# Loading 2 MB image and weight blocks in pieces of 4096 bytes instead of rows of 16384

## Chip, cores and metric

The program runs on all 8 cores of one Trainium2 chip, each with its own share of the work and no exchange between them. The time is that of the slowest core, in microseconds on the device. Each core has the engines PE (matmuls), DVE (vector), ACT (scalar), POOL (GpSimd) and SP, which only issues transfers here, and 16 DMA engines that carry every transfer. SP and ACT have a transfer queue each: queue 1 is SP's, queue 10 is ACT's.

## Reference

Two residual blocks over x of shape 16 x 512 x 64 x 64 (float32), each behind a group normalisation. The first builds a 7 x 7 filter for every image and channel out of the image itself and convolves with it, the second multiplies in the frequency domain.

```
x = x + L0(gn(x)):
    key     = softmax over pixels of (K_w . x + K_b)             # 49 logits for each pixel
    filters = x . key                                            # 512 x 49 for each image
    filters = conv1_w . relu(layernorm(conv0_w . filters + b)) + b
    out     = depthwise 7 x 7 convolution of x with filters
x = x + L1(gn(x)):
    x_ft = fft2(x)
    out  = first 64 and last 64 channels of x_ft, each times its weights (64 x 64 for each frequency)
    out  = real(ifft2(out, zero for the channels between))
```

## The kernel before

A core holds four images; it makes the filters of all four, and its part of the convolution of each. Four parts follow one another. In `prepare` the images come one at a time as 2 MB blocks, 128 rows (one for each partition) of 4096 float32, into the five slots of the buffer `xt`, four blocks for an image. For each image DVE takes statistics of the blocks, PE makes logits and gathers the 49 taps, ACT scales them (`taps_n`, by `rsum`), PE and ACT take them through two dense layers, POOL writes them as bands, SP stores these to HBM (`band`) and reads them back spread out (`bands`). `forward` transforms the images to frequencies, `mix` multiplies with one 2 MB weight block for each of the 33 frequencies kx, and `backward` transforms back.

The convolution is cut into 64 steps that lie between the other work of the first three parts, in an order fixed by tables. A step needs an image piece (`xs`, 315 KB, loaded by SP four steps ahead) and bands. POOL sets the rims of the piece and expands the bands to `ws`, ACT copies `xs` to shift it, ACT or DVE shifts it again, PE multiplies to `conv_ps`, ACT evacuates to `stage`, SP stores to `y_blk` or `y_rest`. Every engine works in the order of its program, so an ACT copy that waits for POOL holds what stands behind it on ACT.

Once the images are done, the slots of `xt` are a ring of five weight blocks. In `mix` ACT asks for the weights of kx + 5 right after it has copied the product of kx out of PSUM, so that a block is asked for five frequencies ahead. Per pair of frequencies PE runs two sets of 128 small products (`m_ps`), two sets of turns (`u_ps`, `t_ps`), the inverse transform (`c_ps`) and one or two convolution steps.

The 2 MB blocks are issued in two places. `load_x` brings image blocks: five from SP at the start (four of image 0, one of image 1), the other eleven from ACT during `prepare`. `load_weights` brings weights: 31 from ACT, two from SP in `forward`. Two more loads of the convolved blocks and two stores of the result, 2 MB each and from ACT, are issued elsewhere.

Of the kernel before, what the change touches and what calls it, by code (L numbers as in the profile page):

```python
# [59 lines left out]
GSTEPS = BLOCK_STEPS  # L60
GPAIRS = GSTEPS * PAIRQ
BR = 3
XR, WR, ST = 4, 4, 3
RIM_OPS = 3
EDGE = 2 * KBLK + 2
# [90 lines left out]
WRING = 5  # L156
# [5 lines left out]
class Conv:  # L162


    def __init__(self, nc, ctx, x_steps, band, y_blk, y_rest):
        def sb(name, shape):
            return ctx.enter_context(nc.sbuf_tensor(name, shape, F32))

        def sem(name):
            return ctx.enter_context(nc.semaphore(name))  # L170

        self.nc, self.x_steps, self.band, self.y_blk, self.y_rest = nc, x_steps, band, y_blk, y_rest
        self.xs = sb("xs", [P, XR, PAIRQ, ERUN])
        self.bands = sb("bands", [P, BR, GPAIRS, WIN])
        self.ws = sb("ws", [P, WR, PAIRQ, 2, PCH, WIN // 2])
# [12 lines left out]
        self.pad_stored = sem("pad_stored")  # L188
        self.bands_in = [sem(f"bands_in{i}") for i in range(BR)]
        self.edged = sem("edged")  # L190
# [33 lines left out]
    def load_bands(self, sp, g):  # L224
# [3 lines left out]
        sp.wait_ge(self.band_stored, 16 * TPAIRS * (img + 1))  # L228
        if g >= BR:
            sp.wait_ge(self.expanded, 2 * GSTEPS * (g - BR + 1))  # L230
        first = self.band[img, pair * WIN:(pair + 1) * WIN]
        src = bass.AP(first.tensor, first.offset, [[PAIRN * WIN, BROWS], [JW, EROWS], [1, GPAIRS * WIN]])
        sp.dma_start(self.bands[:, g % BR].rearrange("p q w -> p (q w)"), src).then_inc(self.bands_in[g % BR], 16)

# [30 lines left out]
    def expand(self, pool, n):  # L265

        g = n // GSTEPS
        if n >= WR:
            pool.wait_ge(self.step_done, n - WR + 1)
        pool.wait_ge(self.bands_in[g % BR], 16 * (g // BR + 1))  # L270
        q0 = PAIRQ * (n % GSTEPS)
# [61 lines left out]
class Spectral:  # L333
# [14 lines left out]

    def load_weights(self, eng, kx):

        eng.dma_start(self.weights[kx % WRING], self.wts[kx]).then_inc(self.w_in[kx % WRING], 16)

    def load_image(self, sp, conv, i):

# [17 lines left out]
def prepare(nc, conv, spectral, xt, x_pix, ap, consts):  # L372

    with ExitStack() as ctx:
# [3 lines left out]
        def sem(name):  # L378
            return ctx.enter_context(nc.semaphore(name))
# [78 lines left out]
        x_in = [sem(f"x_in{j}") for j in range(XSLOTS)]  # L458
# [23 lines left out]
        def load_x(eng, b, slot):  # L482

            first = b % 2
            eng.dma_start(xt[:, slot], x_pix[b, slot - first]).then_inc(x_in[slot], 16)

        block = ctx.enter_context(nc.Block())

# [13 lines left out]
        def _(sp):  # L502
# [40 lines left out]
            for slot in range(NCH):  # L543
                load_x(sp, 0, slot)
            sp.wait_ge(x_in[NCH - 1], 16)
            load_x(sp, 1, kept_slot(1))
            sp.wait_ge(bandw_clear, 1)
            sp.dma_start(conv.band[0:OWN, BROWS * PAIRN * WIN:], bandw[0:OWN, 0, 0, 0, 0:EROWS, :].rearrange("p u q -> p (u q)")
# [45 lines left out]
        def _(act):  # L594
# [22 lines left out]
            def next_image(b, m):  # L617

                act.wait_ge(pe_step["taps"], TURNS * b + CHUNK * (m + 1))
                if b + 1 < IMGS:  # L620
                    load_x(act, b + 1, 1 + m)
                elif m < 2:
                    spectral.load_weights(act, m)
# [1142 lines left out]
```

## Time and profile before

| | us |
|---|---|
| median of 3 runs | 917.74 (911.04 to 921.37) |
| the profiled execution | 912.6 |
| its span on the slowest core (3) | 910.7 |
| spans of the 8 cores | 887.9 to 910.7 |
| PE busy on core 3 | 602.2 (66%) |
| DVE, ACT, POOL busy | 394.4, 329.5, 257.1 |
| moved by DMA on core 3 | 184.37 MB, 202 GB/s over the span |

The profile follows one execution, and its time and the span of core 3 belong together. Times in the rows are microseconds from the start of that span. A packet is the unit that a DMA engine carries at once, here one unbroken run of bytes; every transfer also has small ones of 4 bytes that signal its end. The share of a queue is the time that its packets took, over 16 engines and the stretch.

### The profile page before, as it was taken

What the parts mean: (1) busy time and instruction counts of PE and PEld (TensorE: products, weight loads), DVE (VectorE), ACT (ScalarE), POOL (GpSimd) and SP (SyncE); (2) the same over time, 40 slices, a digit from 0 to 9 for tenths busy, and PEclk for the clock granted to TensorE, in tenths of its full rate; (3) what the DMA queues carried; (4) which work ended last, traced back from release to release, by engine and by line L of the source; (5) the groups of instructions that cost most, each with busy time, mean ns of one, the idle gap of its engine ahead of it and who ended that gap; (6) DMA issues with size and microseconds to landing.
All of it is one profiled execution on the core that took longest, in us unless ns stands there. A gap on an engine that the chain in (4) does not pass through costs nothing. (4 is left out here: it accounts for less than half of the span.)

```text
span 910.7 us, 21076 instructions; the slowest of 8 cores (887.9 to 910.7 us)
## 1 busy us (share of the span) xinstructions
PE 602.2 (66%) x9250; PEld 373.3 (41%) x9250; DVE 394.4 (43%) x756; ACT 329.5 (36%) x425; POOL 257.1 (28%) x430
## 2 busy tenths in 40 slices
PE   0188499459985996774284683567755677567645
PEld 0043454234643372452163462434433444345535
DVE  3748858434853271461421613233322324342217
ACT  0101104684246124763275472134433433334100
POOL 4000002640222023773543634133153314440000
PEclk9998588668675766665598695777877878979778
DMA  9844606941393528634649557999999989988658
GB/s 282 267 112 154 217 1 139 297 132 28 62 297 94 97 43 243 204 116 94 111 141 233 140 174 219 297 262 306 303 298 304 285 270 319 317 276 300 263 121 278
DMA packets 86484, 184.37 MB, mean 202 GB/s; under 512 B 48568, under 2 KB 66744, under 8 KB 77048
## 3 DMA queue, kind: packets, MB, share of 16 engines
q1 hardware_dynamic: 77032, 83.32, 34.6%
q10 hardware_dynamic: 9360, 99.70, 33.6%
q8 instruction: 73, 1.20, 0.6%
q14 instruction: 19, 0.16, 0.1%
HBM read 152.32 MB, written 30.68 MB: 201 GB/s over the span
## 5 line engine op out<-in xcount | busy, mean ns | idle before, releaser
L328 PE MATMUL conv_ps<-xs,ws 128*32 128x256 f32 x2048 | 174.7, 496 | 43.5 <-DMA ident<-in_ident 12.6
L285 ACT COPY xs<-xs 32x2512 f32<-32x2512 f32 x64 | 146.4, 2287 | 71.7 <-POOL xs L261 62.8
L304 DVE COPY xs<-xs 64x2504 f32<-64x2504 f32 x50 | 80.3, 1608 | 208.8 <-ACT xs L285 208.7
L328 PEld LDWEIGHTS conv_ps<-xs,ws 128*32 128x32 f32 x2048 | 75.3, 137 | 130.2 <-issue 74.7
L1460 PE MATMUL m_ps<-xt,xr 128*32 128x64 f32 x4224 | 80.2, 235 | 46.6 <-issue 44.3
L276 POOL TENSOR_TENSOR ws<-bands,ch_mask 128x256 f32<-128x256 f32 x128 | 86.9, 695 | 71.0 <-DMA bands<-band 71.0
L1460 PEld LDWEIGHTS m_ps<-xt,xr 128*32 128x32 f32 x4224 | 72.8, 120 | 59.3 <-issue 57.0
L706 DVE BATCH_NORM_STATS2 stats<-xt 128x6 f32<-128x256 f32 x256 | 84.8, 410 | 24.2 <-DMA xt<-in_x_pix 24.2
L253 POOL COPY xs<-rim 32x144 f32<-32x144 f32 x64 | 26.1, 408 | 239.6 <-DMA xs<-in_x_steps 239.4
L794 DVE STREAM_TRANSPOSE xt<-xt 128x1024 f32<-128x1024 f32 x64 | 73.0, 1206 | 0.0
L923 PE MATMUL z_ps<-xt,kws 32*64 32x512 f32 x1024 | 67.2, 679 | 4.3 <-DVE kws L748 4.3
L1417 ACT COPY yk<-m_ps 128x512 f32<-128x512 f32 x33 | 19.3, 586 | 139.7 <-PE m_ps L1460 139.6
L951 PE MATMUL z_ps<-xt,e_t 128*64 128x512 f32 x256 | 69.2, 696 | 0.0
L1372 DVE COPY xr<-xk 64x256 f32<-64x256 f32 x66 | 37.5, 568 | 72.6 <-PE m_ps L1460 71.4
L296 ACT ACTIVATE stage<-conv_ps,cbias 128x256 f32<-128x256 f32 x128 | 53.8, 472 | 36.9 <-PE conv_ps L328 35.9
L567 POOL TENSOR_TENSOR fshift<-fsum,means 128x4 f32<-128x4 f32 x4 | 0.8, 202 | 234.9 <-ACT filw L662 234.9
L257 POOL TENSOR_TENSOR xs<-xs,edge 32x496 f32<-32x496 f32 x64 | 65.8, 1028 | 0.0
L1489 PE MATMUL c_ps<-yt,gw 128*128 128x512 f32 (+1 forms) x34 | 26.8, 882 | 32.4 <-DVE yt L1390 32.4
L923 PEld LDWEIGHTS z_ps<-xt,kws 32*64 32x64 f32 x1024 | 24.2, 151 | 42.3 <-issue 36.4
L1382 DVE COPY yc<-u_ps 128x256 f32<-128x256 f32 (+1 forms) x34 | 18.9, 604 | 45.6 <-PE u_ps L1472 45.4
L889 PE MATMUL head_ps<-msum,group_avg 128*128 128x16 f32 x8 | 2.4, 380 | 54.3 <-DVE msum L718 54.3
L261 POOL TENSOR_TENSOR xs<-xs,edge 32x144 f32<-32x144 f32 x64 | 38.0, 594 | 0.0
(132 smaller groups left out, 675.2 us busy)
## 6 DMA issues: line engine op xcount, KB each, us to landing
xt<-in_wts ACTq DMA_DIRECT2D x31, 2048.0 KB, 12.3
xt<-in_x_pix ACTq DMA_DIRECT2D x11, 2048.0 KB, 14.2
xs<-in_x_steps SPq DMA_DIRECT2D x64, 315.0 KB, 6.2
y_rest<-stage SPq DMA_DIRECT2D x48, 256.0 KB, 5.7
xt<-in_x_pix SPq DMA_DIRECT2D x5, 2048.0 KB, 18.2
bands<-band SPq DMA_DIRECT2D x16, 512.0 KB, 14.0
spec<-xh SPq DMA_DIRECT2D x2, 2112.0 KB, 11.1
y_blk<-stage SPq DMA_DIRECT2D x16, 256.0 KB, 3.3
```

The lines of the kernel that those rows point to most:

```text
L257: self.nc.gpsimd.tensor_tensor(rows, rows, self.edge[0:QP, :, 2 * KBLK:].unsqueeze(3).broadcast_to([QP, PAIRQ, 2, WO - 1]), ALU.add).then_ ...
L261: self.nc.gpsimd.tensor_tensor(sides, sides, self.edge[0:QP, :, 0:2 * KBLK].rearrange("p q (k s) -> p q k s", s=2), ALU.add).then_inc(self ...
L276: self.nc.gpsimd.tensor_tensor(dst[:, o], wins[:, o].unsqueeze(2).broadcast_to(shape), self.ch_mask[:].unsqueeze(1).unsqueeze(3).broadcast ...
L285: self.nc.scalar.copy(self.xs[QP:2 * QP, n % XR, :, 0:ERUN - 1], self.xs[0:QP, n % XR, :, 1:ERUN]).then_inc(self.copied, 1)
L296: self.nc.scalar.activation(self.stage[:, n % ST, part], self.ps[n % 2][:, part], ACT.Identity, bias=self.cbias[:, img, pair // PAIRQ, hal ...
L304: self.nc.vector.tensor_copy(self.xs[2 * QP:4 * QP, n % XR, :, 0:ERUN - 2], self.xs[0:2 * QP, n % XR, :, 2:ERUN]).then_inc(self.shifted, 1)
L328: ins = self.nc.tensor.matmul(self.ps[n % 2][QP * q:QP * (q + 1), part], lhs, rhs, start=s == 0, stop=s == 1)
L706: done(v.bn_stats(stats[:, slot, c].rearrange("p e t -> p (e t)"), block[:, :, c, :]))
L794: v.transpose(block, block).then_inc(s_turn, 1)
L923: ins = mm(z_ps[TK * h:TK * h + TK, a], kws[part, c, :], rhs, start=c == 0, stop=c == CG - 1)
L951: ins = mm(taps_ps[TK * h:TK * h + TK, :], e_t[:, r % 2, P * k + TK * h:P * k + TK * (h + 1)], x[:, visits(b)[r], k, h].rearrange("p c n - ...
L1460: ins = mm(m_ps[kx % 2][QP * q:QP * (q + 1), FCH * m8:FCH * (m8 + 1)], xr[:, kx % 2, m, :], wk[kx % WRING][:, s, m], start=s == 0, stop=s ...
```

## The change

The two calls that issue 2 MB blocks get a limit for the last dimension of the transfer, so that a row of 16384 bytes goes as four pieces of 4096. What is loaded, where to, the signals and the order of instructions on each engine stay the same.

```
+PIECE = 4096
...
     def load_weights(self, eng, kx):
 
-        eng.dma_start(self.weights[kx % WRING], self.wts[kx]).then_inc(self.w_in[kx % WRING], 16)
+        eng.dma_start(self.weights[kx % WRING], self.wts[kx], max_dma_last_dim=PIECE).then_inc(self.w_in[kx % WRING], 16)
...
             first = b % 2
-            eng.dma_start(xt[:, slot], x_pix[b, slot - first]).then_inc(x_in[slot], 16)
+            eng.dma_start(xt[:, slot], x_pix[b, slot - first], max_dma_last_dim=PIECE).then_inc(x_in[slot], 16)
```

On ACT and SP the issue of such a load then names 128 x 4 x 1024 elements where it named 128 x 4096.

## Rows read from the trace of the kernel before

**Rows 1.** stretches of the run: busy us (instructions) by engine, granted clock, DMA share, GB/s
```profile
560.00:870.00 310.00, 205.94 (x5306) 135.68 (x5298) 102.11 (x139) 106.08 (x127) 90.69 (x144) 0.81 0.90 285
```

**Rows 2.** waits of ACT from 560 to 870: us in total, times, longest
```profile
ACT yk L1417 <- PE m_ps L1460: 139.6, 24, 16.2
```

**Rows 3.** waits of PE from 560 to 870
```profile
PE m_ps L1460 <- issue: 44.3, 19, 6.1
...
PE u_ps L1472 <- issue: 11.5, 3, 6.6
```

**Rows 4.** timeline from 720 to 731: start, us, engine, line, what, [idle before]
```profile
721.17 1.99 PE L1460 MATMUL m_ps<-xt,xr 128*32 128x64 f32 x128
...
729.72 1.54 PE L1472 MATMUL u_ps<-ident,yk 128*128 128x128 f32 x6 [6.56 <-issue]
```

**Rows 5.** DMA queues from 723.2 to 729.7: packets, MB, share of 16 engines
```profile
q8 instruction: 1, 0.02, 0.9%
```

**Rows 6.** DMA queues of the whole run, section 3 of the page
```profile
q8 instruction: 73, 1.20, 0.6%
```

**Rows 7.** DMA queues from 20 to 22
```profile
q1 hardware_dynamic: 33, 0.54, 82.5%
q10 hardware_dynamic: 33, 0.00, 0.9%
```

**Rows 8.** DMA queues from 82 to 100
```profile
q10 hardware_dynamic: 372, 5.55, 98.4%
```

**Rows 9.** DMA from 560 to 870: queues, then issues with KB each and us to landing
```profile
q10 hardware_dynamic: 4320, 62.92, 61.2%
q1 hardware_dynamic: 12667, 24.59, 28.0%
...
xt<-in_wts ACTq DMA_DIRECT2D x28, 2048.0 KB, 12.3
xs<-in_x_steps SPq DMA_DIRECT2D x23, 315.0 KB, 8.5
```

**Rows 10.** DMA issues from 372 to 427
```profile
xs<-in_x_steps SPq DMA_DIRECT2D x10, 315.0 KB, 3.7
```

**Rows 11.** DMA queues from 11 to 15.5
```profile
q1 hardware_dynamic: 66, 1.08, 76.2%
q10 hardware_dynamic: 70, 0.29, 22.3%
```

**Rows 12.** DMA queues from 433.2 to 435.5
```profile
q1 hardware_dynamic: 158, 0.56, 98.0%
```

**Rows 13.** timeline from 149 to 174
```profile
149.72 1.25 SPq L233 DMA_DIRECT2D bands<-band  x2
...
159.13 0.16 DVE L811 TENSOR_TENSOR rsum<-rsum,share 128x1 f32<-128x1 f32 x1
...
164.94 1.18 POOL L276 TENSOR_TENSOR ws<-bands,ch_mask 128x256 f32<-128x256 f32 x2 [18.28 <-DMA bands<-band]
...
168.32 2.29 ACT L285 COPY xs<-xs 32x2512 f32<-32x2512 f32 x1 [8.15 <-POOL xs L261]
...
172.94 0.69 ACT L637 ACTIVATE taps_n<-z_ps,rsum 128x512 f32<-128x512 f32 x1
```

**Rows 14.** timeline from 341 to 366
```profile
353.25 0.16 DVE L811 TENSOR_TENSOR rsum<-rsum,share 128x1 f32<-128x1 f32 x1
356.83 1.18 POOL L276 TENSOR_TENSOR ws<-bands,ch_mask 128x256 f32<-128x256 f32 x2 [19.28 <-DMA bands<-band]
...
360.21 2.28 ACT L285 COPY xs<-xs 32x2512 f32<-32x2512 f32 x1 [7.11 <-POOL xs L261]
...
364.83 0.69 ACT L637 ACTIVATE taps_n<-z_ps,rsum 128x512 f32<-128x512 f32 x1
```

**Rows 15.** timeline from 256 to 262
```profile
261.44 0.69 ACT L637 ACTIVATE taps_n<-z_ps,rsum 128x512 f32<-128x512 f32 x1 [8.99 <-DVE rsum L811]
```

**Rows 16.** timeline from 640 to 668
```profile
667.50 2.28 ACT L285 COPY xs<-xs 32x2512 f32<-32x2512 f32 x1 [10.76 <-POOL xs L261]
```


## The prediction

> **What bounds the kernel now.** I read the stretches first. From 560 to 870 us the core works through the frequency stage (one 2 MB weight load per frequency, 33 frequencies) at 285 GB/s, with the 16 DMA engines busy for 0.90 of the time [rows 1]. The reader is to see that no compute engine comes near that: PE is busy for 206 of 310 us. Then the waits of PE and ACT there. ACT waits 139.6 us for PE's products [rows 2], so PE sets the pace. PE itself waits for no data row of the DMA: 55.8 us of its waits, 22 of them, are put down to "issue", that is to nothing that the instructions show [rows 3]. One of them in detail: the weight products end at 723.16, the next matmul starts at 729.72 [rows 4], and in that gap the queue of kind "instruction" moved a single packet, 0.02 MB, 0.9% of 16 engines over 6.5 us, so about 0.94 us [rows 5]. The page has 73 such packets, 1.20 MB in all [rows 6]: I read these gaps as PE out of instructions, waiting for the next 16 KB of them, which stand behind data in the DMA engines. That is inferred, since no row names it.
>
> How the engines share themselves is seen where two queues are loaded. From 20 to 22 us queue 1 held 16384-byte rows of the image and queue 10 elements of 4 bytes, and each got 33 packets [rows 7]: one packet of one queue, then one of the other, whatever their sizes. So a small packet on one queue pays one whole row of the other. A row alone: 5.55 MB, 339 rows, in 18 us at 98.4%, so 0.984 x 16 x 18 / 339 = **0.836 us** [rows 8]. In the frequency stage this is what the SP queue (queue 1) lives with: a 315 KB image-step load lands in 8.5 us [rows 9], where it takes 3.7 us in a stretch without ACT's loads [rows 10].
>
> **The change part by part.** The number of DMA instructions stays, and so does their order on every engine; each 2 MB load becomes 512 pieces of 4096 bytes, 32 per DMA engine where there were 8 rows.
>
> The price of a piece. If bytes alone count, it is 0.836 / 4 = 0.209 us. Two rows show 4096-byte packets: one by one with image rows, from 11 to 15.5 us, 0.223 x 16 x 4.5 / 70 = 0.229 us, beside rows of 0.762 x 16 x 4.5 / 66 = 0.831 us [rows 11]; and by themselves, filters read back from HBM in overlapping rows, 0.56 MB or 137 packets in 2.3 us at 98.0%, 0.263 us [rows 12]. I take 0.229, whose source lies in whole rows as that of the changed loads does, and keep 0.209 and 0.263 for the range. The Trainium skill (DMA: Bandwidth & Descriptors, Why small descriptors are slow) charges about three cycles per packet on top of one for each 32 bytes; estimated from that, four pieces cost 1.7% more than a row, where the rows above say 0 to 26%.
>
> *Filters of images 0 and 2 (gain).* SP issues the read-back of image 0's filters, 512 KB, 8 packets on each engine, at 149.72, while ACT's loads run, and POOL can expand them at 164.94, 15.2 us later; image 2's come at 356.83, after POOL waited 19.28 us [rows 13, 14]. ACT's copy of the next step needs POOL and waits for it to 168.32 and 360.21, and since ACT works in order, taps_n, whose own input rsum was there at 159.13 and 353.25, starts only at 172.94 and 364.83. From taps_n hang the filters of the next image and all that follows. Each of the 8 packets shares its turn with one ACT packet: 8 x (0.836 - 0.209) = 5.0 us less, 4.9 at 0.229. What is late next is ACT's work ahead of the copy, over 8.15 and 7.11 us before it, and rsum; both end before the copy would start (168.3 - 5.0 = 163.3 and 355.2), so all of it counts: **-10 us**. For image 1 I count nothing: there taps_n waits for rsum itself [rows 15].
>
> *Instruction packets in the frequency stage (gain).* Each of the 22 waits stands at least one ACT packet behind: 22 x (0.836 - 0.209) = 13.8 us. At the least it is 0, if what stands ahead of an instruction packet is a depth of bytes already fetched, which pieces don't change. At most all goes but the packet's own 0.94 us: 55.8 - 22 x 0.94 = 35 us. I take -14, one turn each, since one turn is all that rows 7 prove.
>
> *Image steps behind the SP queue (gain).* Once in this stage, at 667.50, ACT waits 10.76 us for POOL's step [rows 16], which comes late as its image load stands in a queue with filters and stores. With turns a quarter as long it comes sooner; the bounds are 0 and 10.8, and I take -5, as PE may have other work for part of it.
>
> *What the DMA engines leave room for.* In the stage queue 10 takes 61.2% and queue 1 28.0% [rows 9], 0.892 together, which leaves 0.108 x 310 = 33 us. At 0.229 us a piece queue 10 needs 0.612 x (4 x 0.229 / 0.836 - 1) = 0.059 more, 18 us, and 15 us are left. The 19 us of the two gains lie between these; I take **-17 us**.
>
> *The first image (loss).* Four loads stand before the first statistics, 32 rows on each engine: 32 x (4 x 0.229 - 0.831) = **+2.7 us**, 0 at equal price.
>
> *At nothing.* Each later load takes 8 x (4 x 0.229 - 0.836) = 0.6 us longer if pieces cost more; the cover of the weights is the ring of five buffers: a weight is asked for five frequencies, 5 x 310 / 33 = 47 us, ahead of its use and lands in 12.3 us [rows 9], and no wait of PE for a weight is among the rows. If that cover went, the price is the slower rival's. ACT's issue of a load (512 pieces to describe) runs beside its copies; once it doesn't, each of 28 costs at most the 0.6 us that an issue of 128 pieces takes on SP (1.25 us for two [rows 13]), 17 us.
>
> Sum: -10 - 17 + 2.7 = -24. The profiled execution took 912.6 us (span 910.7); its sum is 888. The median of the runs, 917.7, lies 5.1 above it, and the runs spread from 911 to 921, so the time to compare is **893 us**.
>
> **The rivals.** *Instructions wait by packets, not by bytes.* If a fixed number of packets stands ahead of an instruction packet, its wait falls to a quarter, the 35 us come, and the stage gains what the engines leave, 33 us: -10 - 33 = -43, 875 on the median's scale. For it: the gap of rows 4 is far longer than one turn. Against it: nothing shows what stands ahead.
>
> *Only the filters come sooner.* Instruction packets wait by bytes, and other waits take the place of the one that goes: -10 + 2.7 = -7, 910 us, within what can be told from no change. For it: PE's other waits lie right behind. A near relation gives no change at all, 918: the four pieces of a row are served in one turn.
>
> *Slower: the weights become the bound.* Queue 10's share times r plus 0.280 reaches 1 at r = 1.176, a piece of 0.246 us; from there PE waits for weights once the ring has run dry. At 0.263 the stage needs 0.612 x 1.258 + 0.280 = 1.05 of its time, +16 us, and the first image +7; the filters still give 10 back: +13, 931 us. For it: rows 12 and the full engines. Against it: rows 11, whose packets are of the same kind as the new ones and cost less.
>
> *Slower too: a turn takes many pieces.* If ACT's turn held nine pieces, each filter packet would stand behind 9 x 0.209 = 1.88 us, and the filters would land 8 x (1.88 - 0.836) = 8.4 us later, twice: +17, 935 us. The Trainium skill (DMA: Bandwidth & Descriptors, Queues, rings and completion order) has an engine drain a packet of some 9 to 17 descriptors before it goes to the next queue, which would do this. Rows 7 differ: there 33 elements of 4 bytes took 33 turns, not four, so I give it little.
>
> **How the numbers follow.** The forecast (870 to 908) has 0.60, the rival by packets 0.08, only the filters or no change 0.19, the weights as bound 0.10, turns of many pieces 0.03. A measurement of this kernel can tell about 1%, 9 us, from no change. Faster by more: 0.60 + 0.08 less what of the forecast's lower end lies within 9 us, 0.66; within: 0.21; slower: 0.13. The range is 870 to 922: it holds the forecast, half of the rival by packets and both cases of no change; the other half of that rival lies below it and the two slower ones above, 0.17 together.
>
> **What would show it.** In the changed profile queue 10 has some 16,000 packets more (42 loads by 384), POOL's waits for the filters of images 0 and 2 fall from 18 and 19 us to about 13 and 14, taps_n follows rsum by 9 and 7 us where it was 13.8 and 11.6, PE's issue waits in the frequency stage fall from 56 to about 42 us, and image steps land in 6 us or less there. It is wrong if the share of queue 10 in that stage goes over 70% and PE's waits name the weights; if the issue waits stay; or if taps_n moves and the next image's statistics don't.

## The result and the profile after

The kernel with pieces ran in 901.6 us (median of 22 runs, 889.7 to 917.7) beside 909.3 (900.3 to 929.4) for the kernel before, run on the same chip. The ratio is **0.9856, 95% interval 0.9816 to 0.9895**: faster by 1.4%, where the prediction had 893 of 917.7, 2.7%. It isn't the ratio of these two medians (0.9916), because in more than half of the changed kernel's runs the cores of a die ran at a lower granted clock and took longer, and the ratio leaves such runs out. The direction is right; about half of the predicted gain isn't there.

The profiled execution took 903.0 us. Rows are shown of core 3, whose rows stand ahead of the prediction, and every size is a mean over the eight cores of a profiled execution, as the granted clock differs between cores: core 3 had 0.769 before and 0.813 after; cores 2 and 3 before (0.773, 0.769) and 6 and 7 after (both 0.782) had the lowest. The marks between stages are the starts of `taps_n` for images 0 to 3, of the first products of `forward` and of the frequency stage, and of its last product.

| us, mean of 8 cores | before | after | images | weights | p1024 | quarter | start_rows |
|---|---|---|---|---|---|---|---|
| start to taps_n 0 | 89.7 | 91.8 | 91.6 | 88.9 | 95.3 | 91.6 | 89.3 |
| taps_n 0 to 1 | 82.4 | 77.9 | 77.9 | 82.8 | 85.7 | 77.8 | 78.1 |
| 1 to 2 | 84.4 | 84.4 | 83.3 | 83.7 | 85.3 | 82.3 | 82.2 |
| 2 to 3 | 99.6 | 95.6 | 98.9 | 94.2 | 91.9 | 93.9 | 93.9 |
| 3 to forward | 89.6 | 88.3 | 89.0 | 88.5 | 88.3 | 87.9 | 88.1 |
| forward | 109.5 | 109.9 | 110.6 | 109.5 | 109.2 | 109.3 | 109.4 |
| frequency stage | 299.5 | 293.7 | 297.2 | 294.0 | 301.4 | 248.7 | 293.4 |
| span | 897.4 | 884.5 | 891.2 | 884.4 | 899.8 | 834.5 | 877.3 |

The span is 12.9 us shorter: 2.1 lost at the start, 4.5 and 4.0 gained at the filters of images 0 and 2, 1.3 behind them and 5.8 in the frequency stage. Without the four cores just named these are 1.5 lost, then 4.4, 4.6, 1.6 and 5.8 gained, so the clock doesn't make them. The right-hand columns are experiments, below.

Filters of image 0 in the changed kernel, timeline of core 3, for [rows 13]; the number in brackets is the idle time ahead and what ended it:
```profile
147.25 1.25 SPq L234 DMA_DIRECT2D bands<-band  x2
...
157.00 1.18 POOL L277 TENSOR_TENSOR ws<-bands,ch_mask 128x256 f32<-128x256 f32 x2 [11.38 <-DMA bands<-band]
...
157.84 0.37 DVE L812 TENSOR_TENSOR rsum<-rsum,share 128x1 f32<-128x1 f32 x1
...
160.40 2.29 ACT L286 COPY xs<-xs 32x2512 f32<-32x2512 f32 x1 [1.49 <-POOL xs L262]
...
165.02 0.69 ACT L638 ACTIVATE taps_n<-z_ps,rsum 128x512 f32<-128x512 f32 x1
```
Issue to expansion is 9.75 us where it was 15.2, ACT's copy waits 1.49 us for POOL where it waited 8.15, and `taps_n` follows `rsum` by 7.2 us where it followed by 13.8. Image 2, for [rows 14]:
```profile
323.61 1.83 SPq L234 DMA_DIRECT2D bands<-band  x3
...
331.81 0.16 DVE L812 TENSOR_TENSOR rsum<-rsum,share 128x1 f32<-128x1 f32 x1
334.16 1.18 POOL L277 TENSOR_TENSOR ws<-bands,ch_mask 128x256 f32<-128x256 f32 x2 [14.76 <-DMA bands<-band]
...
337.54 2.29 ACT L286 COPY xs<-xs 32x2512 f32<-32x2512 f32 x1 [5.08 <-POOL xs L262]
...
342.16 0.69 ACT L638 ACTIVATE taps_n<-z_ps,rsum 128x512 f32<-128x512 f32 x1
```
On this core `taps_n` follows `rsum` by 10.4 us where it followed by 11.6. Over eight cores `taps_n` follows `rsum` by 9.1 us beside the filters of image 0 (13.7 before) and by 9.4 beside those of image 2 (13.4 before): 4.6 and 4.0 less, which is what the stages gained. Beside the filters of image 1, for [rows 15], it still waits for `rsum` itself:
```profile
247.64 0.69 ACT L638 ACTIVATE taps_n<-z_ps,rsum 128x512 f32<-128x512 f32 x1 [7.77 <-DVE rsum L812]
```

The frequency stage of core 3, 534 to 824 us. Waits of PE (total, times, longest), for [rows 3]:
```profile
PE m_ps L1461 <- issue: 43.1, 17, 4.8
...
PE u_ps L1473 <- issue: 7.9, 3, 3.6
```
DMA queues (packets, MB, share of 16 engines) and landings, for [rows 9]:
```profile
q10 hardware_dynamic: 15072, 62.92, 65.7%
q1 hardware_dynamic: 11744, 23.44, 27.0%
...
xt<-in_wts ACTq DMA_DIRECT2D x28, 2048.0 KB, 14.4
xs<-in_x_steps SPq DMA_DIRECT2D x22, 315.0 KB, 8.2
```
PE's waits for instructions are still there: 51 us, where [rows 3] have 55.8, and over eight cores 54.9 where it was 54.6. Image steps land in 8.2 us, not in 6 or less. What went is ACT's wait for POOL's step, the 10.76 us of [rows 16]: none on this core, and from 11.2 to 0.2 us within the stage in the mean of eight.

### The profile page after: what moved, and what is told of

Its sections match the earlier page's. It is cut to its first block and busy times, and to the rows that moved or that the text cites. A ratio compares the mean times of both kernels' runs of the same rounds, so it can differ in the third digit from the quotient of the medians.

```text
span 901.2 us, 21076 instructions; the slowest of 8 cores (865.6 to 901.2 us)
## 1 busy us (share of the span) xinstructions
PE 594.3 (66%) x9250; PEld 370.1 (41%) x9250; DVE 386.7 (43%) x756; ACT 329.3 (37%) x425; POOL 255.9 (28%) x430
## 5 line engine op out<-in xcount | busy, mean ns | idle before, releaser
L329 PE MATMUL conv_ps<-xs,ws 128*32 128x256 f32 x2048 | 168.3, 481 | 40.2 <-DMA ident<-in_ident 12.5
L305 DVE COPY xs<-xs 64x2504 f32<-64x2504 f32 x50 | 77.1, 1544 | 199.3 <-ACT xs L286 199.2
L329 PEld LDWEIGHTS conv_ps<-xs,ws 128*32 128x32 f32 x2048 | 73.3, 134 | 122.6 <-issue 66.2
L277 POOL TENSOR_TENSOR ws<-bands,ch_mask 128x256 f32<-128x256 f32 x128 | 83.1, 665 | 59.4 <-DMA bands<-band 59.4
L1373 DVE COPY xr<-xk 64x256 f32<-64x256 f32 x66 | 31.4, 476 | 78.3 <-PE m_ps L1461 77.1
L1383 DVE COPY yc<-u_ps 128x256 f32<-128x256 f32 (+1 forms) x34 | 18.8, 598 | 49.9 <-PE u_ps L1473 49.7
L249 POOL TENSOR_TENSOR edge<-rim,edge_mask 32x160 f32<-32x160 f32 x64 | 34.5, 539 | 14.1 <-POOLq L1010 11.0
## 6 DMA issues: line engine op xcount, KB each, us to landing
xt<-in_x_pix ACTq DMA_DIRECT2D x11, 2048.0 KB, 16.5
```

Source lines behind the costliest of these rows:

```text
L249: self.nc.gpsimd.tensor_tensor(self.edge[0:QP], pairs.broadcast_to([QP, PAIRQ, EDGE]), self.edge_mask[0:QP].unsqueeze(1).broadcast_to([QP, ...
L277: self.nc.gpsimd.tensor_tensor(dst[:, o], wins[:, o].unsqueeze(2).broadcast_to(shape), self.ch_mask[:].unsqueeze(1).unsqueeze(3).broadcast ...
L305: self.nc.vector.tensor_copy(self.xs[2 * QP:4 * QP, n % XR, :, 0:ERUN - 2], self.xs[0:2 * QP, n % XR, :, 2:ERUN]).then_inc(self.shifted, 1)
L329: ins = self.nc.tensor.matmul(self.ps[n % 2][QP * q:QP * (q + 1), part], lhs, rhs, start=s == 0, stop=s == 1)
```

## Experiments

### Which load gives which stage

```
# images: pieces for load_x alone
-eng.dma_start(self.weights[kx % WRING], self.wts[kx], max_dma_last_dim=PIECE)
+eng.dma_start(self.weights[kx % WRING], self.wts[kx])
# weights: pieces for load_weights alone
-eng.dma_start(xt[:, slot], x_pix[b, slot - first], max_dma_last_dim=PIECE)
+eng.dma_start(xt[:, slot], x_pix[b, slot - first])
```


> Only the image blocks go in pieces of 4096 bytes, the weights stay in rows of 16384. Stages are means over the 8 cores. If a filter packet pays one packet of ACT's queue for each turn, the gain lies where ACT loads images beside the filters: start +2 us, taps_n of image 0 to that of image 1 shorter by 4.5, image 2 to 3 not shorter (ACT loads weights there), frequency stage not shorter: ratio about 0.997. Rival, the filters come sooner for another reason that all pieces share (fewer bytes in flight from any load): image 2 to 3 gains 4 here too, ratio about 0.993.

> Only the weights go in pieces of 4096 bytes, the image blocks stay in rows. By turns: start 0, image 0 to 1 nothing, image 2 to 3 shorter by 4 us, frequency stage shorter by 6, ratio about 0.989. If the 6 us of the frequency stage are not from the weights' pieces but follow from cores that arrive sooner, or are chance, the stage stays at 299 us and the ratio is about 0.995.

Ratios 0.9941 (0.9912 to 0.9970) and 0.9877 (0.9839 to 0.9915). Core 3 of the first, POOL's and ACT's waits at the filters of image 0, then of image 2:
```profile
161.78 1.18 POOL L277 TENSOR_TENSOR ws<-bands,ch_mask 128x256 f32<-128x256 f32 x2 [13.49 <-DMA bands<-band]
165.17 2.29 ACT L286 COPY xs<-xs 32x2512 f32<-32x2512 f32 x1 [3.53 <-POOL xs L262]
...
346.60 1.18 POOL L277 TENSOR_TENSOR ws<-bands,ch_mask 128x256 f32<-128x256 f32 x2 [21.55 <-DMA bands<-band]
349.99 2.29 ACT L286 COPY xs<-xs 32x2512 f32<-32x2512 f32 x1 [11.60 <-POOL xs L262]
```
and of the second:
```profile
163.64 1.18 POOL L277 TENSOR_TENSOR ws<-bands,ch_mask 128x256 f32<-128x256 f32 x2 [17.86 <-DMA bands<-band]
167.02 2.29 ACT L286 COPY xs<-xs 32x2512 f32<-32x2512 f32 x1 [7.93 <-POOL xs L262]
...
335.94 1.18 POOL L277 TENSOR_TENSOR ws<-bands,ch_mask 128x256 f32<-128x256 f32 x2 [14.27 <-DMA bands<-band]
339.32 2.29 ACT L286 COPY xs<-xs 32x2512 f32<-32x2512 f32 x1 [3.87 <-POOL xs L262]
```
The waits fall only where the load beside the filters goes in pieces: images beside image 0's filters, weights beside image 2's. Over eight cores POOL's waits are 18.0 and 18.8 us before, 13.2 and 19.1 with `images`, 18.2 and 14.6 with `weights`. The frequency stage shortens by 5.5 us with the weights' pieces; with `images` by 2.3, although nothing in it was changed there, so stages of two profiles differ by about that much without a cause here. ACT's waits for POOL in the stage are 7.3 us with `images` and 0.4 with `weights`. So the rival that all pieces share one cause falls.

### Smaller pieces

```
-PIECE = 4096
+PIECE = 1024
```


> Both loads in pieces of 1024 bytes. By turns the filters of images 0 and 2 land another 8 x 0.15 = 1.2 us sooner, and taps_n to taps_n is shorter by as much. Price of a piece: 0.02 us over its bytes (the 0.229 of the prediction) would make queue 10 need 38% more, 0.84 + 0.28 of the frequency stage, over 1: the stage takes 335 us, ratio 1.02; at the 3% that four pieces cost over a row in the changed profile, about 0.006 us a piece, 12% more, which still fits, and the stage stays at 294 us. Instruction packets of PE: if a number of packets stands ahead of them, request to start falls from a median of 4.4 to about 2.5 us and PE's waits for them from 76 to about 40 us a core; if bytes stand ahead, both stay.

Ratio 1.0034 (1.0004 to 1.0064): the gain is gone. POOL's waits fell a little further, 12.1 and 13.4 us in the mean, and taps_n 2 to 3 by 3.7 us more (2.0 beside the 93.9 of `start_rows`), yet 0 to 1 took 85.7. The timeline of ACT on core 0 shows why:
```profile
161.65 13.13 ACTq L486 DMA_DIRECT2D xt<-in_x_pix  x2
174.82 2.29 ACT L286 COPY xs<-xs 32x2512 f32<-32x2512 f32 x1 [12.59 <-issue]
```
The line spans two issues of an image load, 2,048 pieces each: the first took 0.37 us, then came a wait for PE, and the second, from 165.40 on, held ACT for 9.4 us. A load before them had been asked for at 157.48, so it is the third within 8 us; over eight cores it took 5.5 to 10.1 us. With 512 pieces the same two issues span 4.13 us on core 3 of the changed kernel, of which the two issues are 0.37 each and the rest the wait for PE. So ACT's copy and all behind it start late, with the filters there. The start, 95.3 us, has the same: its third image load from ACT took 0.6 to 4.2 us to issue, just ahead of taps_n 0. In the frequency stage of core 3, the queues' shares (555 to 850 us), then the waits of ACT (555 to 855) and of PE (540 to 840):
```profile
q10 hardware_dynamic: 56152, 60.94, 70.4%
q1 hardware_dynamic: 11664, 23.29, 26.4%
```
```profile
ACT zt L1424 <- issue: 19.8, 4, 5.8
```
```profile
PE m_ps L1461 <- issue: 49.9, 20, 5.6
```
Two readings. A row's bytes took 786 ns as one packet, 809 as four (changed kernel) and 897 as sixteen, means over all such packets of the stage; at 1.14 times a row's price the engines are full to 0.97, and ACT again loses time in its issues: those of weights that took over 1 us sum to 53 us a core. And PE's waits for instructions didn't fall with packets a sixteenth as large. Over eight cores, the gaps over 0.8 us ahead of PE's weight loads that end right behind an instruction packet sum to 74.0, 76.4 and 74.4 us a core with rows, 4096 and 1024 (another count than PE's waits above, and larger). That they are waits for instructions can be counted: in the stage 41 packets come for some 10,500 instructions of PE, 256 to a packet, and in the kernel before 134 of 140 gaps over 1.2 us that end 0.9 to 1.6 us after such a packet, on eight cores, end at the same place in PE's count of instructions modulo 256, one place for each core. The time from asking for such a packet to its start has a median of 4.1, 4.2 and 4.5 us. (That the request falls where this count enters the packet before, 256 instructions earlier, is inferred, the same way for each kernel.) If turns, or a fixed number of ACT's packets, stood ahead of it, this time would have fallen.

```
# quarter: a quarter of each weight block from the sixth on
+part = slice(0, HW if kx < WRING else HW // 4)
-eng.dma_start(self.weights[kx % WRING], self.wts[kx], max_dma_last_dim=PIECE)
+eng.dma_start(self.weights[kx % WRING][:, part], self.wts[kx][:, part], max_dma_last_dim=PIECE)
```


> Pieces of 4096 as in the changed kernel, but from the sixth weight block on only the first quarter of each is loaded (the other three quarters of the products use what lay in the buffer). If ACT's loads are what an instruction packet stands behind, its median wait falls from 4.4 to about 2 us and PE's waits for instructions from 76 to under 45 us a core, and the frequency stage gains about as much, 25 us or more (ratio 0.97). If the wait is the fetch's own or queue 1's, both stay and the stage gains under 8 us.

Ratio 0.9318 (0.9258 to 0.9378). The frequency stage took 248.7 us, 45 less than with whole blocks. PE on core 3 from 539 to 789:
```profile
PE m_ps L1463 <- issue: 23.5, 10, 4.8
...
PE u_ps L1475 <- issue: 3.7, 3, 1.9
```
```profile
q10 hardware_dynamic: 4320, 18.88, 25.7%
```
The median time to an instruction packet fell from 4.2 to 1.7 us, and the sum of gaps from 76 to 50. So ACT's loads do make PE wait, and what counts is how many bytes they carry: `quarter` also has a quarter of the packets, but four times as many in `p1024` changed nothing. Some 26 of the 45 us are these gaps; PE's busy time fell too, from 192 to 175 us, at a granted clock of 0.89 where it was 0.83, so not all the gain is the queue's.

```
# halves: each block from the sixth on in two loads of 1 MB, the second behind inverse_out or the convolution steps
+def load_half(self, eng, kx, half):
+    part = slice(HW // 2 * half, HW // 2 * (half + 1))
+    eng.dma_start(self.weights[kx % WRING][:, part], self.wts[kx][:, part], max_dma_last_dim=PIECE
+                  ).then_inc(self.w_in[kx % WRING], 16)
...
-                            spectral.load_weights(act, kx + WRING)
+                            spectral.load_half(act, kx + WRING, 0)
...
+                late = [kx + WRING for kx in ks(p) if kx + WRING < HALFK] if p < KPAIRS else []
...
+                for kx in late[:1]:
+                    spectral.load_half(act, kx, 1)
                 if p < KPAIRS:
                     steps(step_at(p))
+                for kx in late[1:]:
+                    spectral.load_half(act, kx, 1)
...
-pe.wait_ge(w_in[kx % WRING], 16 * (kx // WRING + 1))
+pe.wait_ge(w_in[kx % WRING], 16 + 32 * (kx // WRING))
```


> The changed kernel, with each weight block from the sixth on asked for in two halves of 1 MB at different places of ACT's program (after the product's copy, and after the inverse's copy or the convolution step). The bytes are the same. If an instruction packet waits for the backlog that stands on ACT's queue, shorter backlogs cut its median from 4.2 to about 3 us and PE's waits for instructions from 76 to about 60 us a core, and the frequency stage gains about 10 (ratio 0.975). If it waits for what a busy DMA engine has in flight, whatever is queued behind, both stay, and the ratio stays within 0.5% of the changed kernel's 0.9856.

Ratio 0.9879 (0.9823 to 0.9936); median 4.1 us, gaps 79.2 us a core, frequency stage 296.1 (292.9 without cores 6 and 7, which took 309 and 304). Neither the median nor the gaps fell. The halves landed in 11.3 us (median of eight cores) where whole blocks took 14.1, so the weights asked for and not yet landed came to 2.2 MB in the mean of the stage, where they were 3.0 with whole blocks of 4096, 2.4 with rows and 3.7 with 1024. Over these four the median is 4.1, 4.2, 4.1 and 4.5 us: between 2 and 4 MB, how much is queued makes little difference. `quarter` had 0.3 MB queued, so whether an instruction packet stands behind the bytes queued or behind what a busy DMA engine has in hand stays open.

### Turns, measured by themselves

Three kernels change the side of the turn that the change left alone, the filters, on the kernel before (with the buffer of the filters set to zero at the start, and the destination cut to the same shape as the source).

```
-src = bass.AP(first.tensor, first.offset, [[PAIRN * WIN, BROWS], [JW, EROWS], [1, GPAIRS * WIN]])
+src = bass.AP(first.tensor, first.offset, [[PAIRN * WIN, BROWS], [JW, EROWS], [1, GPAIRS * WIN // 4]])       # thin
+src = bass.AP(first.tensor, first.offset, [[PAIRN * WIN, BROWS // 4], [JW, EROWS], [1, GPAIRS * WIN]])       # few
+src = bass.AP(first.tensor, first.offset, [[PAIRN * WIN, BROWS], [JW, EROWS // 4], [1, GPAIRS * WIN]])       # spread
```


> The kernel before (all rows of 16384), but every read-back of filters brings only the first quarter of each of its 128 rows (the convolution uses zeros for the rest): as many packets, a quarter of the bytes. If each filter packet waits for a row of ACT's queue, whatever its own size, POOL's waits for the filters of images 0 and 2, 18.0 and 18.8 us, fall by no more than the packets' own time, 8 x (0.209 - 0.052) = 1.3, to about 16.7 and 17.5. If a queue gets its share by bytes, they fall like those of the next run.

> The kernel before, but every read-back of filters brings only 32 of its 128 rows whole (zeros for the rest): a quarter of the packets and the same bytes as the last run. By turns six of eight go on each engine, 6 x (0.836 + 0.209) = 6.3 us: POOL's waits fall to about 11.7 and 12.5, and taps_n to taps_n of images 0 to 1 and 2 to 3 is shorter by about 5 each. By bytes: as in the run before.

> As few, but the 32 rows are taken as 16 groups of 2 where they were 4 groups of 8. In few at most 4 or 5 of the 32 packets were under way at once, against up to 19 of 128 before: they lay on four DMA engines, eight on each as before, and took as long (8.3 us against 8.9 on core 3). If the groups set the engines, 16 groups put two packets on each of 16 engines, and by turns the read-back takes 2 x 1.05 = 2.1 us where it took 8.9, POOL's waits for the filters of images 0 and 2 fall to about 12, and taps_n to taps_n is shorter by 4 to 5 us each. If the time goes by something else than packets on an engine, it stays as in few.

All three read back the same bytes, a quarter, and leave the other three quarters of the filters at zero. POOL at the filters of image 0, core 3 of `thin`, `few` and `spread`, where [rows 13] have 18.28:
```profile
165.87 1.18 POOL L279 TENSOR_TENSOR ws<-bands,ch_mask 128x256 f32<-128x256 f32 x2 [18.80 <-DMA bands<-band]
```
```profile
164.88 1.18 POOL L279 TENSOR_TENSOR ws<-bands,ch_mask 128x256 f32<-128x256 f32 x2 [18.94 <-DMA bands<-band]
```
```profile
157.31 1.19 POOL L279 TENSOR_TENSOR ws<-bands,ch_mask 128x256 f32<-128x256 f32 x2 [11.67 <-DMA bands<-band]
...
160.70 2.29 ACT L288 COPY xs<-xs 32x2512 f32<-32x2512 f32 x1 [1.94 <-POOL xs L264]
```

| image 0, mean of 8 cores | before | thin | few | spread | after | p1024 |
|---|---|---|---|---|---|---|
| packets on an engine | 8 | 8 | 8 on four engines | 2 | 8 | 8 |
| first packet to end of last, us | 8.7 | 6.8 | 8.2 | 2.3 | 4.7 | 4.2 |
| POOL's wait, us | 18.0 | 16.5 | 17.9 | 11.2 | 13.2 | 12.1 |
| queue 10's packets meanwhile, on an engine | 6.9 | 4.7 | 9.1 | 2.0 | 10.4 | 18.3 |
| taps_n 0 to 1, us | 82.4 | 81.0 | 82.2 | 75.8 | 77.9 | 85.7 |

`few` missed what was expected of it, and the trace says why: at most 3 to 5 of its 32 packets were under way at once, so it had kept eight on an engine. (Its 9.1 is a mean over sixteen engines, of which twelve had no filter packet.) The Trainium skill (DMA: Bandwidth & Descriptors, Why a DMA increments its semaphore by 16 and not by 1) has a transfer use the largest number of engines up to 16 that divides the slowest dimension of both sides, which is 4 here and 16 in `spread`; the trace agrees as far as it shows packets under way, 3 to 5 here and 6 to 11 in `spread`. The two make the test cleaner than it was meant: as many rows, same bytes, and the packets on an engine differ. 8.2 us became 2.3, and taps_n 0 to 1 went from 82.2 to 75.8.

The mean of `thin` hides two groups of cores. On cores 0, 3, 4 and 7 queue 10 passed 7.4 to 7.9 rows on an engine meanwhile, the filters took 8.6 to 9.5 us and POOL waited 18.1 to 18.8: packets of a quarter the size gained nothing there. On cores 1, 2, 5 and 6 queue 10 paused (1.1 to 2.8 rows on an engine) and the filters took 4.2 to 5.0 us, with the same eight packets; POOL's wait fell to 11.0 and 12.8 on two of them. So the 1.5 us of the mean come from a pause of queue 10 and not from smaller packets, and the time goes by how many rows pass in between. Why queue 10 paused, with two loads already asked for, isn't shown. At image 2, where `thin` gained 3.9 us (18.8 to 14.9), more than expected, only 0.6 to 6.1 rows passed on an engine.

The ratios are 0.9929 (0.9882 to 0.9975), 0.9893 (0.9805 to 0.9981) and 0.9715 (0.9597 to 0.9833), the last two from two runs each. With three quarters of the filters zero, the later stages run at another granted clock (0.79 from 400 to 530 us in each of the three, mean of eight cores, where before has 0.76), so only the image stages are compared.

### A better version

```
# start_rows: SP's five image loads at the start stay rows
+piece = HW * 4 if b == 0 or (b, slot) == (1, kept_slot(1)) else PIECE
 eng.dma_start(xt[:, slot], x_pix[b, slot - first], max_dma_last_dim=piece)
# mixed: as start_rows, and in load_weights
+piece = 1024 if kx < 3 else PIECE
# p2048: as start_rows, and
-PIECE = 4096
+PIECE = 2048
```


> The changed kernel, but the five image loads of SP at the start go in rows of 16384 again. If the first image is later only because four pieces take longer than a row, the start loses its +2 us and the rest stays as in the changed kernel: ratio 0.9835 (the two parts alone gave 0.9941 and 0.9877, and 2 us of 900 are 0.002). If the start's loads don't matter to the end, 0.9856 as the changed kernel.

> As the last, and the first three weight blocks, which load beside the filters of image 2, go in pieces of 1024. Turns: 8 x 0.15 = 1.2 us off image 2 to 3 beside what 4096 gives, ratio 0.982. With pieces of 1024 everywhere that stage took 91.9 us, 2.3 to 3.7 less than with 4096. If 1024-byte loads stall ACT's issue here, as two image loads did (13.1 us for two issues), the stage is no shorter and the ratio is 0.984 or more.

> As start_rows, with pieces of 2048 for every load of ACT. Turns: filters of images 0 and 2 land 8 x 0.1 = 0.8 us sooner each. Price: between the 809 ns that a row's bytes take as four pieces in the frequency stage and the 897 as sixteen, about 840: queue 10 needs 4% more there. Instruction packets: median 4.1 to 4.5 us as at 16384, 4096 and 1024. If ACT's queue has room for three loads of 1024 pieces, image 0 to 1 takes 77 us and the ratio is 0.983; if its issue stalls as with 1024 bytes, image 0 to 1 goes back to 82 us or more, ratio 0.99.

Ratios 0.9837 (0.9807 to 0.9867), 0.9826 (0.9787 to 0.9865) and 0.9855 (0.9820 to 0.9891). In the profiles the start lost its 2 us (89.3, 89.2 and 88.9 us), the weights in 1024 brought taps_n 2 to 3 from 93.9 to 93.1 and the 2048 pieces to 92.8. With 2048 the third of the image loads that follow one another beside image 0's filters held ACT for 3.8 to 4.9 us on four cores (0.4 to 1.0 on the others), yet 0 to 1 stayed at 77.8. In time none of the three can be told from the others or from the changed kernel; `start_rows` is the one whose extra gain the stages explain.

## Why the prediction was right or wrong

The time lies in the stated range and on the forecast side, but the range of 870 to 922 held no change at all too, so that says little. Of the two gains forecast, the filters came as reasoned, and the frequency stage gave 5.8 us of 17: its main term didn't come at all. One of the prediction's own signs of being wrong, "if the issue waits stay", came true.

**Filters of images 0 and 2, -10 forecast: 4.5 and 4.0, 8.5, measured.** Mechanism shown from both sides, by the load (`images`, `weights`) and by the filters (`few`, `spread`). The size is a little off because turns aren't strictly one for one when pieces are small: while eight filter packets passed, queue 10 got 6.9 rows, but 10.4 pieces of 4096, 13.5 of 2048, 18.3 of 1024. So the filters took 4.0 us less (8.7 to 4.7), not 5.0. At 1024 they took only another 0.5 less: the filters' own packets took 314 ns there, 232 beside pieces of 4096 and 305 beside rows. That 0.5 is within the spread of profiles, as `start_rows` took 5.5 with the same 4096 pieces beside these filters. The Trainium skill (DMA: Bandwidth & Descriptors, Queues, rings and completion order) has an engine drain some 9 to 17 descriptors of a queue before it changes; no run here shows as many, the most is 18.3 for eight filter packets, 2.3 in a turn.

**Image 1, nothing forecast: nothing measured.** 84.4 both times, 83.0 and 82.7 without the four cores of the lowest clock.

**Instruction packets in the frequency stage, -14 forecast: 0 measured.** This is the step that failed, the wait of an instruction packet: "each of the 22 waits stands at least one ACT packet behind", carried over from rows 7, two queues that both hold data. Piece size from 16384 to 1024 left these waits where they were (54.6 us before, 54.9 after; 4.1, 4.2 and 4.5 us from request to start); only fewer bytes from ACT shortened them. The lower bound given for the term came, and its reason (bytes, not turns) fits what the runs show; I had chosen between ends without a row that showed an instruction packet waiting a turn. That the gaps are waits for instructions held: they end at multiples of 256 instructions, and they shrank with ACT's loads in `quarter`.

**Image steps behind the SP queue, -5 forecast: perhaps most of the stage's 5.8.** ACT's waits for POOL's step fell by 11 us, PE's waits for `yc`, which comes behind them, from 10.7 to 6.6 us, the only wait of PE in the stage that moved by more than 2 us. That landings of image steps would fall to 6 us or less was wrong (8.5 to 8.2 us): it is one late step that came sooner, not all. That the stage is shorter because of it is argued, not shown, and core by core the link is loose: in the kernel before, core 6 had 2.3 us of ACT's wait and core 2 had 16.9, with stages of 298.9 and 298.8 us. 2.3 us of the 5.8 are within what `images` shows without cause. That the size came near is in part luck.

**Room on the DMA engines, a cap of -17 on the stage: never reached.** Queue 10 went from 62.8% to 65.7% of core 3's stage, 5% more, and in the packets' own time 3%, where 10% was forecast. The term that was too large is the price of a piece, 0.229 us from [rows 11]; in the stage a piece cost 0.202 us, close to the 0.209 of bytes alone.

**The first image, +2.7 forecast: 2.1 measured, for another reason.** The image's packets took 26.0 us of an engine where they took 25.9, so the price of a piece gave almost nothing. Up to the image's last packet queue 10 got 117 small packets on each engine where it had got 96, 0.4 us, and the time in which an engine moved nothing rose from 1.5 to 2.8 us, why isn't shown. That it hangs on the pieces is: with `start_rows` the start is back at 89.3. The number was near by luck; its step was not right.

**The rivals.** The weights as bound: `p1024` filled the engines to 0.97, as its sum would have it at 1.14 times the price, and the stage lost the gain; at 4096 the price is far from it. Turns of many pieces: not here, even at 1024. Only the filters sooner: the ratio puts the result at 904.5 on the scale of 917.7, 5.5 below this rival's 910 and 11.5 above the forecast. The result lies nearer to it than to the forecast. Its part on instruction packets was right, and it has none of the 5.8 us of the frequency stage.

**ACT's issue, at nothing:** right at 512 pieces (0.33 us became 0.37 to 0.43 for one), not so at 2,048, where single issues took up to 10 us and the gain was lost.

## What to carry to other kernels

Where a short transfer on one queue shares the engines with a long one on another, count packets on each engine, not bytes: either cut the long one's rows or spread the short one's packets over more engines, and expect most but not all of a row's time per packet back. Cut only the loads that run beside something short, keep rows where nothing waits (worth 2 us in the stages here, too little to tell in time), and stop before an issue holds its engine. Don't carry a queue's behaviour over to another kind of traffic (here instruction packets) without a row that shows it there.

## What the hardware showed that was not expected

- An issue can hold its engine: the third image load that ACT asked for within 8 us took 5.5 to 10.1 us to issue with 2,048 pieces a load, 3.8 to 4.9 on half of the cores with 1,024, and 0.37 with 512.
- PE's instruction packets start 4.1 to 4.5 us after they are asked for (where the request is inferred) while ACT's loads run, whatever the packet size, with 2.2 to 3.7 MB of weights on the way, and 1.7 us with 0.3 MB on the way.
- Queue 10 gets more than one packet in a turn as its packets get smaller: 0.9 of 16384 bytes, 1.3 of 4096, 1.7 of 2048, 2.3 of 1024 for each filter packet.
- Four pieces cost 3% more than a row in the frequency stage, sixteen cost 14% more.
